# A token stage with four slots a buffer, a later transpose, a reordered start and a later load of weights

**Profiler page.** One profiled execution on the slowest core, in us unless ns is written; L12 is line 12 of the kernel. 1 busy time (PEld: TensorE's weight loads), 2 busy tenths in 40 slices (PEclk: granted clock), 3 DMA queues, 4 the chain that ended last, 5 costly groups with the idle time before them and its releaser, 6 DMA issues.

```text
span 763.5 us, 18231 instructions
## 1 busy us (share of the span) xinstructions
PE 635.7 (83%) x4372; PEld 525.8 (69%) x4373; DVE 448.4 (59%) x1611; ACT 301.1 (39%) x634; POOL 421.1 (55%) x495
## 2 busy tenths in 40 slices
PE   4788879999987787776735999999999999996585
PEld 3576656787765676665624878888888888885453
DVE  2655537888874887788761444544544545454474
ACT  0012145565553756666512333333333333331022
POOL 2455536667670477777770555655555555566231
PEclk9899999999997989999877999999999999999698
DMA  9667516655553234432224576676776655553894
GB/s 315 199 206 227 179 63 181 173 147 138 142 143 108 84 126 133 130 124 104 98 105 124 178 233 211 201 234 205 217 222 194 200 175 162 160 166 104 290 390 194
DMA packets 85816, 133.36 MB, mean 175 GB/s; under 512 B 13584, under 2 KB 65040, under 8 KB 85776
## 3 DMA queue, kind: packets, MB, share of 16 engines
q1 hardware_dynamic: 64560, 88.96, 39.6%
q0 software_dynamic: 13440, 36.83, 13.1%
q10 hardware_dynamic: 7776, 7.08, 2.7%
HBM read 134.21 MB, written 54.83 MB: 248 GB/s over the span
## 4 chain that ended last, share of the span: by engine, by line
SPq 27%; issue 26%; PE 18%; POOL 12%; DVE 6%; DMA 4%; ACT 4%; ACTq 1%; POOLq 0%; DVEq 0%
SPq L428 8%; SPq L420 7%; SPq L103 6%; PE bank L1094 3%; PE bank L1228 3%; POOL dispatched_rows L524 3%; POOL shared L504 3%; POOL rs L475 3%; PE bank L1287 3%; DMA xe<-dispatched_rows 2%; ACT dsp L646 2%; SPq L375 2%; PE bank L1132 1%; POOL sc L512 1%; PE bank L1110 1%
## 5 line engine op out<-in xcount | busy, mean ns | idle before, releaser
L534 POOL DMA_INDIRECT expert_rows<-shared,ids x172 | 164.9, 959 | 138.6 <-DVE shared L1053 107.7
L1287 PE MATMUL bank<-shared,pr 128*128 x688 | 164.1, 382 | 0.0
L1287 PEld LDWEIGHTS bank<-shared,pr 128*128 128x128 f32 x688 | 125.1, 192 | 13.8
L1043 DVE TENSOR_SCALAR kept_ids<-xe,lowest,cst 128x1 uint32<-128x1 uint32 x172 | 39.2, 269 | 156.4 <-ACT pr L661 147.3
L524 POOL DMA_INDIRECT dispatched_rows<-dsp,desti x108 | 106.1, 982 | 32.5 <-issue 32.5
L475 POOL TENSOR_TENSOR rs<-ve,minus_half 128x1 f32<-128x1 f32 x72 | 43.8, 610 | 117.2 <-DVE ve L728 115.5
L655 ACT ACTIVATE pr<-bank 128x512 f32<-128x512 f32 x86 | 51.4, 597 | 98.8 <-PE bank L1265 98.7
L1303 PE MATMUL bank<-shared,pr 128*128 x344 | 88.4, 380 | 0.0
L661 ACT ACTIVATE pr<-bank 128x256 f32<-128x256 f32 x86 | 33.0, 384 | 99.7 <-PE bank L1287 99.7
L1265 PE MATMUL bank<-cst,xe 128*128 128x128 f32 x344 | 53.4, 278 | 15.6 <-DMA xe<-dispatched_rows 15.6
L1265 PEld LDWEIGHTS bank<-cst,xe 128*128 128x128 f32 x344 | 42.3, 143 | 28.7 <-issue 11.9
(11 more groups left out here) (168 smaller groups left out, 1194.8 us busy)
## 6 DMA issues: line engine op xcount, KB each, us to landing
shared<-w_moe SPq DMA_DIRECT2D x172, 384.0 KB
xe<-dispatched_rows SPq DMA_DIRECT2D x172, 129.0 KB
shared<-expert_rows SPq DMA_DIRECT2D x18, 768.0 KB, 6.2
dispatched_rows<-xe SPq DMA_DIRECT2D x65, 129.0 KB, 3.0
shared<-patches_t SPq DMA_DIRECT2D x18, 384.0 KB, 3.4
shared<-patches SPq DMA_DIRECT2D x18, 384.0 KB, 4.0
shared<-v_rows SPq DMA_DIRECT2D x96, 72.0 KB
expert_rows<-shared,ids POOLq DMA_INDIRECT x172
```

Of the source, the lines that this page charges most:

```text
L534: pool.indirect_dma_start(ys, bass.IndirectOffsetOnAxis(ap=ids2[:, u, i:i + 1], axis=0), ye[:, u, i, :], None).then_inc(y_sent[u], 16)
L1287: last = pe.matmul(banks[2 + u % 2][:, i * 2 * INTER:(i + 1) * 2 * INTER], xeT[:, u % 2, i, c, :], w[:, c * 2 * INTER:(c + 1) * 2 * INTER] ...
```

**Old kernel.**

| what | value |
|---|---|
| time, median of 3 runs | 767.42 us (765.82 to 767.51) |
| the profiled execution | 765.4 us, span 763.5 us |
| TensorE busy (PE) | 635.7 us, 83% |
| VectorE busy (DVE) | 448.4 us, 59% |
| GpSimd busy (POOL) | 421.1 us, 55% |
| ScalarE busy (ACT) | 301.1 us, 39% |

**Computes.**

```python
x = layer_norm(x, g1, b1)                      # over the 768 numbers of a patch
x = jnp.einsum('bnp,pd->bnd', x, W_mlp) + b_mlp
h = layer_norm(x, g2, b2)                      # over 256
qkv = h @ w_qkv                                # attention begins
...
h = _layernorm(h + attention(h))
h = _layernorm(h + _moe_forward(h))            # 64 experts, 6 per token
```

**Patch.** The buffers of the token stage get a fourth slot, and the token products go round banks 2, 3, 4 and 0. The transposes and the values come one step later, the store of `h` too, and ScalarE takes the store behind its copies. The mean of the scaled weights comes from a product with g1/768 on TensorE, and scaling and centring are one VectorE operation for each chunk. The constants load behind tile 1, `w_v` with them; the other attention weights behind tile 5, the later weights behind tile 7. The rotation's scratch moves to where the first patches were, so the rotation waits for their statistics.

```diff
-A_SLOTS = 3
+A_SLOTS = 4
+TOK_BANKS = (2, 3, 4, 0)
...
-            sp.dma_start(cst[:, :], consts).then_inc(S["consts_in"], 16)
             sp.dma_start(g1s[:, :], g1_col).then_inc(S["tok_w_in"], 16)
...
                 if isinstance(t, int) and t == 1:
-                    for dst, src in ((wv, w_v), (wq, w_q), (wk, w_k), (wqs, w_qs), (wks, w_ks)):
+                    sp.dma_start(cst[:, :], consts).then_inc(S["consts_in"], 16)
+                    sp.dma_start(wv[:, :, :], w_v).then_inc(S["wv_in"], 16)
+                if isinstance(t, int) and t == 5:
+                    for dst, src in ((wq, w_q), (wk, w_k), (wqs, w_qs), (wks, w_ks)):
                         sp.dma_start(dst[:, :, :], src).then_inc(S["weights_in"], 16)
-                if isinstance(t, int) and t == 2:
+                if isinstance(t, int) and t == 7:
                     for dst, src in ((wo, w_o), (gw, gate_w), (wsh, w_shared), (dsh, d_shared)):
                         sp.dma_start(dst[:, :, :], src).then_inc(S["late_in"], 16)
...
-            tail = walk(act, TILES, [(store_h, 2), (hT_out, 3), (v_out, 4)], A_SLOTS, hold=True)
+            tail = walk(act, TILES, [(hT_out, 4), (v_out, 5), (store_h, 3)], A_SLOTS, hold=True)
...
             dve.wait_ge(S["tok_w_in"], 48)
+            dve.tensor_scalar(g1m[:, :], g1s[:, :], 1.0 / PATCH, None, ALU.mult).then_inc(S["g1_scaled"], 1)
+            dve.wait_ge(S["wtg_mean"], 1)
             for c in range(PC):
-                last = dve.tensor_scalar(wtg[:, c, :], wt[:, c, :], g1s[:, c:c + 1], None, ALU.mult)
-            last.then_inc(S["wtg_ready"], 1)
-            dve.wait_ge(S["wtg_mean"], 1)
-            dve.scalar_tensor_tensor(out=wtg, in0=banks[0][:, 0:D].rearrange("p (a n) -> p a n", a=1).to_broadcast([P, PC, D]), scalar=-1.0 / PATCH,
-                                     in1=wtg, op0=ALU.mult, op1=ALU.add).then_inc(S["wtg_centred"], 1)
+                dve.scalar_tensor_tensor(out=wtg[:, c, :], in0=wt[:, c, :], scalar=g1s[:, c:c + 1], in1=banks[0][:, 0:D],
+                                         op0=ALU.mult, op1=ALU.subtract).then_inc(S["wtg_centred"], 1)
...
+                if isinstance(t, int) and c == 0:
+                    dve.wait_ge(S["x_stats"], 2 * TILES)
...
             pe.wait_ge(S["tok_w_in"], 48)
+            pe.wait_ge(S["g1_scaled"], 1)
+            for c in range(PC):
+                last = pe.matmul(banks[0][:, 0:D], g1m[:, c:c + 1].to_broadcast([P, P]), wt[:, c, :], start=(c == 0), stop=(c == PC - 1))
+            last.then_inc(S["wtg_mean"], 1)
...
-            pe.wait_ge(S["wtg_ready"], 1)
-            pe.wait_ge(S["consts_in"], 16)
-            for c in range(PC):
-                last = pe.matmul(banks[0][:, 0:D], const["ones"], wtg[:, c, :], start=(c == 0), stop=(c == PC - 1))
-            last.then_inc(S["wtg_mean"], 1)
-            pe.wait_ge(S["wtg_centred"], 1)
...
-            tail = walk(pe, TILES, [(turn_h, 3), (values, 4), (tok, 0)], A_SLOTS, hold=True)
+            tail = walk(pe, TILES, [(turn_h, 4), (values, 5), (tok, 0)], A_SLOTS, hold=True)
...
+                if isinstance(t, int) and t == 0:
+                    pe.wait_ge(S["weights_in"], 16 * 4)
+                    pe.wait_ge(S["h_sum"], TILES)
```

More of the change, by code:

```diff
@@ L186, in program @@
         g1s = sb("g1s", [P, PC])
+        g1m = sb("g1m", [P, PC])
         b1s = sb("b1s", [P, PC])
@@ L202, in program @@
         names = ("steps_settled pool_settled pe_settled sp_settled consts_in weights_in tok_w_in small_in late_in "
-                 "half_set wtg_ready wtg_mean wtg_centred bias_mm tok_bias_ready xi_exp xi_rec bias_set "
+                 "half_set wv_in g1_scaled wtg_mean wtg_centred bias_mm tok_bias_ready xi_exp xi_rec bias_set "
                  "x_stats x_var x_rstd tok_mm "
@@ L247, in program @@
         vbd, _n = carve(_n, [PAIRS, 2, HEADS, VW], "r i h w")
-        tmp, _n = carve(_n, [4, CT], "n t")
         assert _n <= SHARED_W
+        tmp, _n = carve(0, [4, CT], "n t")
+        assert _n <= 2 * PACK * CT
         sc = sb("sc", [P, 2, HEADS, SEQ])
@@ L349, in load_x @@
                 if isinstance(t, int) and t == 1:
-                    for dst, src in ((wv, w_v), (wq, w_q), (wk, w_k), (wqs, w_qs), (wks, w_ks)):
+                    sp.dma_start(cst[:, :], consts).then_inc(S["consts_in"], 16)
+                    sp.dma_start(wv[:, :, :], w_v).then_inc(S["wv_in"], 16)
+                if isinstance(t, int) and t == 5:
+                    for dst, src in ((wq, w_q), (wk, w_k), (wqs, w_qs), (wks, w_ks)):
                         sp.dma_start(dst[:, :, :], src).then_inc(S["weights_in"], 16)
-                if isinstance(t, int) and t == 2:
+                if isinstance(t, int) and t == 7:
                     for dst, src in ((wo, w_o), (gw, gate_w), (wsh, w_shared), (dsh, d_shared)):
                         sp.dma_start(dst[:, :, :], src).then_inc(S["late_in"], 16)
-            walk(sp, TILES, [(load_x, 0)], A_SLOTS)
+            walk(sp, TILES, [(load_x, 0)], A_SLOTS, peel=2 * A_SLOTS)
             for u in range(A_SLOTS):
-                sp.wait_ge(v_stored[u], 16 * (TILES // A_SLOTS))
-                sp.wait_ge(h_stored[u], 16 * (TILES // A_SLOTS))
+                sp.wait_ge(v_stored[u], 16 * in_slot(u))
+                sp.wait_ge(h_stored[u], 16 * in_slot(u))
             sp.wait_ge(S["zeros_set"], 1)
@@ L744, in h_sum @@
                 wait(dve, S["h_scaled"], t - A_SLOTS + 1)
-                dve.scalar_tensor_tensor(out=hl[:, u, :], in0=banks[2 + u][:, 0:D], scalar=rs[:, u, :], in1=tok_bias[:, :],
+                dve.scalar_tensor_tensor(out=hl[:, u, :], in0=banks[TOK_BANKS[u]][:, 0:D], scalar=rs[:, u, :], in1=tok_bias[:, :],
                                          op0=ALU.mult, op1=ALU.add).then_inc(S["h_sum"], 1)
@@ L1093, in tok @@
                 for c in range(PC):
-                    last = pe.matmul(banks[2 + u][:, 0:D], xT[:, u, c, :], wtg[:, c, :], start=(c == 0), stop=(c == PC - 1))
+                    if isinstance(t, int) and t == 0:
+                        pe.wait_ge(S["wtg_centred"], c + 1)
+                    last = pe.matmul(banks[TOK_BANKS[u]][:, 0:D], xT[:, u, c, :], wtg[:, c, :], start=(c == 0), stop=(c == PC - 1))
                 last.then_inc(S["tok_mm"], 1)
@@ L1099, in turn_h @@
                 wait(pe, S["hT_out"], t)
+                if isinstance(t, int) and t == 0:
+                    pe.wait_ge(S["consts_in"], 16)
                 for c in range(DC):
@@ L1107, in values @@
                 if isinstance(t, int) and t == 0:
-                    pe.wait_ge(S["weights_in"], 16 * 5)
+                    pe.wait_ge(S["wv_in"], 16)
                 for c in range(DC):
```

**After the run.** The edit saved 2.5% of the run time.

The changed kernel takes 747.02 us (median of 4 runs, 743.87 to 752.11) against 766.62 us of the kernel before beside it: ratio 0.9751, 95% interval 0.9722 to 0.9779, or 19.6 us less. The profiled execution of the change is the fastest of the four, 743.87 us, so its span is 21.5 us shorter than that of before. TensorE's busy time goes only from 635.7 to 631.5 us; the other 17.3 us of the shorter span are idle time of TensorE that went.

A forecast was written before the change was run, and what follows sets the result against it. The prediction took TensorE, at 3.7 us a tile, to bound the token stage. Gains of 7.3, 11.7 and some 2 us made 21 us; less 4 for weight loads and 1 for the tail, 767.4 - 16 = 751 us, range 744 to 759.

The forecast's parts named there:

- The stage runs at TensorE's 3.7 us a tile: Token stage: with one more tile of lag and the store behind the copies, 3.7 us a tile instead of 4.64.
- forecast 7.3: Token stage, tiles 9 to 17: 37.1 us less eight tiles at 3.72 us, a gain of 7.3 us.
- forecast 11.7: Token stage, tiles 0 to 9: 44.8 us falls to 33.1 us, a gain of 11.7 us.
- forecast 2: Start: constants leave the queue's front and weight scaling leaves the path to the mean, a gain of some 2 us.
- forecast gain of 21 us ahead of the deductions: Token stage and start: 7.3, 11.7 and some 2 us together, before the costs of DMA and tail.
- 4 us taken back: Tiles 5 to 8: 2.1 MB of weights cost up to 6.7 us, partly hidden by four slots; 4 us off the gain.
- the way to the other side: Token stage: DMA stays at 218 GB/s, 17.8 MB take 82 us, time 769 us; chance of slower 0.03.
- The part ascribed to four slots: Tiles 5 to 8: four slots hide a part of the up to 6.7 us that the weights' loads cost.
- The 1 us taken off for a longer tail: End of token stage: the last tile's values end one step later, 1 us off the gain.

**Why the prediction held, and which of its terms missed.**

- **The forecast was 751 us with a range of 744 to 759; 747.0 us was measured.** The direction and the way the gain comes about held; the size was 16 us where 19.6 us came, and two of the terms that were taken off the gain were not there.
- **The main cause is the lag of the transposes together with the place of the store of `h` on ScalarE.** The kernel before with these two alone took 747.3 us (ratio 0.9756 to before; the whole change 0.9751), and the whole change without these two 765.2 us (ratio 0.9987). The prediction asked for both; either one alone brings most of the gain. With the store back ahead of the copies but the longer lag kept the kernel took 748.0 us, with the old lag but the store behind the copies 751.0 us.
- **How it works.** In the kernel before a loop ran through four engines. GpSimd scales a tile and ScalarE issues its store; ScalarE copies the turned tile before it; TensorE then transposes the scaled tile, forms values, and forms the token products of a tile three further on; VectorE and GpSimd make the statistics of that tile, and behind these GpSimd scales the next tile but one. ScalarE's trace shows the store's issue and then, only after it, the copies. The Trainium skill, "PSUM — Partial Sum Buffer", section "Engine vs sequencer instructions", says that ScalarE's queue is strict FIFO. The trace agrees: between 26 and 76 us the first copy of a tile waited ten times, 34.6 us without the longest wait, and what ended these waits was the scaled tile that the store ahead of it needed. With lag and order put back the loop took 9.31 us for two tiles, 4.65 us each. With only the lag put back (the store behind the copies) it took 7.84 us, 3.92 us a tile. With only the order put back the loop serves three tiles by the lags, an estimated 3.1 us each (9.31/3), under the 3.67 us of TensorE, and TensorE was busy without a gap. The two halves are not a sum: at the new lag the order is worth nothing clear, at the old lag it is worth most of the gain (765.2 to 751.0 us).
- **The stage runs at TensorE's 3.7 us a tile: held.** After the change the chain from 29.90 us on is TensorE alone at 3.67 us a tile. From the sum of tile 9 to that of tile 17 it is 29.3 us where it was 37.1, a gain of 7.8 us (forecast 7.3; the prediction took 3.72 us a tile where its rows add up to 3.68, which gives 7.7). From the first token product to the sum of tile 9 it is 33.7 us where it was 44.8, a gain of 11.1 us (forecast 11.7). The first token product came 16.94 - 14.91 = 2.0 us earlier (forecast 2), so the forecast gain of 21 us ahead of the deductions held in this pair of traces. The 2 us are the least sure of it: the kernel before with the lag and the store's place alone changed, and so with the old start, had its first token product at 15.93 us, 1.0 us behind the whole change. The constants that left the front of the queue are 355 KB in the profile, not 345.
- **The step that failed: 4 us taken back because the weights' loads were to hold TensorE up among tiles 5 to 8.** No such cost showed. The prediction had scaled one window, 218 GB/s at a DMA share of 0.68, up to a full rate of 320 GB/s. After the change the window 30 to 35 us moved 405 GB/s at a share of 1.04, with TensorE busy for all of it, and none of the compute engines waited for a DMA between 20 and 76 us. That ends the way to the other side too, in which the DMA stays at 218 GB/s. The kernel before had shown the higher rate already: 366 GB/s at a share of 0.97 from 10 to 20 us, when the weights came. They also came earlier than forecast, from 25.5 to 35.1 us, while TensorE was at the products of tiles 4 to 6, and they were 1.9 MB and not 2.1, as `w_v` had gone ahead. With the loads back at the front the kernel took 747.3 us, the same. The Trainium skill, "HBM Reference", section "Specifications (TRN2)", puts a core that streams alone at about 425 GB/s, well above its share when both cores of a pair stream; the 405 GB/s lie just under that. The part ascribed to four slots fell with it: with three slots the kernel took 746.5 us.
- **The 1 us taken off for a longer tail, as the values end one step later, had the wrong sign.** From the sum of tile 17 to the first attention score it is 77.92 to 91.77 us, 13.9 us, where it was 98.82 to 114.56, 15.7 us. With lag and order put back it was 96.78 to 112.14 us, 15.4 us, and with only the lag put back 82.99 to 96.60 us, 13.6 us. So the tail shortens with the store behind the copies at the old lag too, and the longer lag adds nothing clear; that the loop runs on through the last tiles would explain it, but no run tests that alone.
- **What is left over.** Start, tiles and tail sum to 22.8 us at the first score; the profiled span is 21.5 us shorter and the medians lie 19.6 us apart. Of the 1.3 us, 1.0 us has gone by the end of the expert stage, whose last transposes of rows are 21.8 us earlier (691.4 to 669.6 us). The rest no run here resolves: the four times of the changed kernel spread over 8 us. The new start shows in the traces, at 1 to 2 us, and not in the times.

**What to carry to other kernels.**

When a pipeline stage runs slower than its busiest engine, follow the chain once round until it comes back to the same line, and divide by the tiles that the round serves: one more step of lag adds a tile to the divisor, and an instruction taken out shortens the round. A DMA issue on ScalarE that waited for a late result held back the copies listed after it here; list such an issue last, or where its data is old. A full rate scaled up from a window that wasn't full is no price: look in the same trace for a window in which the DMA was full, and ask whether anything waits for the transfers at all.

**What the runs showed of the hardware.**

TensorE's granted clock fell in one stall of the start. In the kernel before TensorE stood idle for 4.10 us ahead of the transposes at 33.37 us, while VectorE set up the score bias (2.75 us), and the scaled tile, store and copies followed. The clock was granted in full until 31 us and at 0.50, the lower of its two levels (1.2 of 2.4 GHz), from 32 to 38 us. TensorE in the timeline of before, 24 to 40 us, then its windows of 5 us:

```profile
26.51 2.76 PE L1094 MATMUL bank<-shared 128*128 128x256 f32 x12
33.37 0.66 PE L1101 MATMUL bank<-cst,shared 128*128 128x128 f32 x2 [4.10 <-ACT shared L558]
33.82 1.91 PE L1110 MATMUL bank<-wv,shared 128*128 128x256 f32 x4
35.52 4.24 PE L1094 MATMUL bank<-shared 128*128 128x256 f32 x12
```

```profile
30.00:35.00 5.00, 1.64 (x5) 1.49 (x6) 3.31 (x12) 0.66 (x2) 4.40 (x7) 0.67 0.56 184
35.00:40.00 5.00, 5.00 (x17) 4.02 (x17) 0.20 (x1) 1.04 (x3) 0.00 (x0) 0.65 0.17 56
```

The twelve products took 4.24 us, most of it at the lower level, instead of 2.76 us. From 39 us the clock was full again. With lag and order put back in the changed kernel the stall was 3.94 us and the clock of the window from 30 to 35 us 0.50; with only one of them put back the stall was 2.8 us, and in the whole change 1.65 us, and the clock was 1.00 in all windows from 20 to 45 us. So in these traces, one of each kernel, either half of the pair also saves the slow stretch. It costs some 2.5 us by the chain (0.66 + 1.71 + 4.15 us for transposes, values and products in the slow stretch of the run with both put back, 0.41 + 0.97 + 2.60 us later in the same run), which is part of the 11.1 us gained from the first token product to the sum of tile 9.
